# Layer 0's expert outputs fetched with an accumulating DMA, and a new order around the convolution

## The chip, the cores and the metric

The kernel runs on one core of a Trainium2 chip. A core has TensorE (PE), VectorE (DVE), ScalarE (ACT), GpSimd (POOL) and the DMA queue SP. Each has its own instruction stream and waits for the others on semaphores. The metric is the device time of one execution in microseconds (us).

## The reference

Two layers over x of shape (16, 16, 16, 128), that is 4096 tokens of 128 channels, f32:

```python
x = x + L0_conv(ln(x))                       # attention along rows, 8 heads
t = t + L0_ffn(ln(t))                        # 8 experts, top 2 of each token
x = x + conv3x3(ln(x), kernel, groups=8) + bias
t = t + L1_ffn(ln(t))                        # 8 experts, top 1, GELU

def L0_ffn(x):                               # Wg, W1, W2
    top_logits, top_idx = top_k(x @ Wg, 2)
    combine = sum(one_hot(top_idx) * softmax(top_logits))
    return sum(combine[:, e] * (silu(x @ W1[e]) @ W2[e]) for e in range(8))
```

## The kernel before

The tokens lie in two halves of 16 tiles of 128. The residual `X` (128 x 2 x 16 x 128, f32) stays in SBUF from the first load to layer 1's experts. Each engine's stream is written out by hand; an order that several engines must share is the list `TURNS` (lines 59 to 69), which gives each transposition through the two PSUM banks `p_t` its place, and the engine that empties the bank.

Layer 0's expert loop (L528 to L548 on GpSimd, L714 on TensorE) takes 71 tiles of 128 slots. GpSimd gathers the rows of a tile, TensorE multiplies, VectorE scales (L1374), and SP stores the result in the DRAM tensor `by_slot`. A token has two slots there, its first and its second choice.

The stretch that the change is in follows. GpSimd waits for the last store (L394), then issues 64 indirect fetches (`fetch_choices`, L510), 128 rows of 512 B each: for each half s, group g of four tiles, tile and choice k, from `by_slot` into `ws`. VectorE waits for a group's four fetches of one choice (L1401, L1403) and adds them to `X` (L1402, L1404), then takes the statistics of the layer norm (L1081). `variances`, ScalarE's square root (L859), `scales` and `apply` (L1116 on VectorE, L869 on ScalarE) normalise the group. TensorE turns it ("CT", L585), ScalarE writes it into the padded image `xpad_hi` (L938), and VectorE the rest of its rounding into `xpad_lo` (L1412). The convolution (s, b) of a quarter of a half is 27 matmuls of 128 x 512 (L705), and needs the groups b and b + 1. ScalarE takes the result with the bias (L945), TensorE turns it back ("CO"), VectorE adds it to `X` (L1418) and takes the statistics for layer 1's experts. Then the tokens are turned ("RT1") and the router's logits computed (L663).

Layer 1's experts need both halves: the ranks (L672), the tables (`places`, `tables`), the normalised rows in DRAM (SP, L449), which wait for the weights of the softmax (L1161), which wait for ScalarE's exponentials (L913). ScalarE normalises 16 tiles of a half for layer 1's experts in one go (L869). Then the loop of 39 tiles runs; in it GpSimd both gathers (L535) and writes results (L542), and VectorE's L1376 does what L1374 does in layer 0.

SP, in order: stores of layer 0's loop, the residual of half 0 (after convolution (0, 3)), then, after the last fetch, layer 1's weights, then the residual of half 1.

Of the kernel before, what the change touches and what calls it, by code (L numbers as in the profile page):

```python
# [44 lines left out]
def tiles_of(layer):  # L45
# [16 lines left out]
    + [group for g in range(4) for group in (("OT", 0, g, "D"), ("ETV", 1, 2 * g, "A"), ("ETV", 1, 2 * g + 1, "A"))]  # L62
    + [("RT0", 0, 0, "D")] + [("OT", 1, g, "A") for g in range(4)]
    + [("RT0", 0, 1, "D")] + [("RT0", 0, g, "A") for g in (2, 3)] + [("RT0", 1, g, "A") for g in range(4)]
    + [("CT", 0, g, "D") for g in range(3)] + [("CO", 0, 0, "D"), ("CT", 0, 3, "D")]
    + [("CO", 0, 1, "D"), ("CO", 0, 2, "D"), ("CT", 1, 0, "D"), ("CO", 0, 3, "D")] + [("RT1", 0, g, "A") for g in range(4)]
    + [("CT", 1, 1, "D"), ("CT", 1, 2, "D"), ("CO", 1, 0, "D"), ("RT1", 1, 0, "A"), ("CT", 1, 3, "D")]
    + [("CO", 1, 1, "D"), ("RT1", 1, 1, "A"), ("CO", 1, 2, "D"), ("RT1", 1, 2, "A"), ("CO", 1, 3, "D"), ("RT1", 1, 3, "A")]
)
# [8 lines left out]
def program(nc, x, w_qkv, w_out, b_out, Wg, W1a, W2a, conv_k, conv_b, Ws, bs, W1b, b1, W2b, b2, out):  # L78
    with ExitStack() as ctx:
# [3 lines left out]
        def sem(name):  # L83
            return ctx.enter_context(nc.semaphore(name))
# [9 lines left out]
        ws = sb("ws", [P, 6, NT, P])  # L94
        Q, K, V = 0, 1, 2
        O = K
        YA, YB, CO = 0, 2, 4
        RT = 0
        XNC = 5
        hidden = sb("hidden", [P, 2 * RING, FF])  # L100
# [121 lines left out]
        pairs_used, exp_tab_ready = sem("pairs_used"), sem("exp_tab_ready")  # L222
        y_loaded = [[sem(f"y_loaded{s}_{g}") for g in range(4)] for s in range(HALVES)]
        y2_loaded = [[sem(f"y2_loaded{s}_{g}") for g in range(4)] for s in range(HALVES)]
        y_added = sem("y_added")
        conv_done, co_ready = sem("conv_done"), sem("co_ready")
        src_ready, to_ready, wt_ready = sem("src_ready"), sem("to_ready"), sem("wt_ready")
        xg_loaded = [sem(f"xg_loaded{u}") for u in range(UNROLL)]
# [68 lines left out]
        def last_in_space(n):  # L297

            return max((i for i in NORMS.values() if i < n and space(i) == space(n)), default=None)

        def normal(stage, s):

            if stage.startswith("conv"):
                return (spare, ws[:, XNC, :, :])[s]
            return xd[:, s * NT:(s + 1) * NT, 0:P]

        def parts_before(who, n):

            return sum(len(norm_parts(who, stage)) for (stage, _), i in NORMS.items() if i < n)

        def wait_normal(eng, stage, s, g):
            if (stage, s) not in NORMS:
# [157 lines left out]
        def _(pool):  # L470
# [32 lines left out]
                wait_all_normal(pool, stage, s)  # L503
                pool.tensor_tensor(X[:, s, :, :], X[:, s, :, :], bias[:, None, :].to_broadcast([P, NT, P]), ALU.add).then_inc(biased, 1)

            def fetch_choices(s, g):

                for t in range(4 * g, 4 * g + 4):
                    for k, loaded in enumerate((y_loaded, y2_loaded)):
                        pool.indirect_dma_start(  # L510
                            out=ws[:, (YA, YB)[k] + s, t, :], out_offset=None, in_=by_slot,
                            in_offset=bass.IndirectOffsetOnAxis(ap=pos_i[:, 0, k, NT * s + t:NT * s + t + 1], axis=0)).then_inc(loaded[s][g], 16)

            def clear_padding():
                for xp in (xpad_hi, xpad_lo):
# [51 lines left out]
            pool.wait_ge(exp_tab_ready, 1)  # L567
            clear_padding()
            wait_outputs(pool, 0)
            for s in range(HALVES):  # L570
                for g in range(4):
                    fetch_choices(s, g)
            number(1)
            mixture(1)

# [2 lines left out]
        def _(pe):  # L578
# [9 lines left out]
            def turn_half(stage, s, norm, g):  # L588
                wait_normal(pe, norm, s, g)
                turn(stage, s, g, [normal(norm, s)[:, 4 * g + i, :] for i in range(4)])  # L590
# [119 lines left out]
            def turn_back(s, b):  # L710
                pe.wait_ge(co_ready, 4 * s + b + 1)
                turn("CO", s, b, [ws[:, CO, 4 * b + i, :] for i in range(4)])
# [93 lines left out]
            turn_half("CT", 0, "conv", 1)  # L806
            convolve(0, 0)
            turn_half("CT", 0, "conv", 2)
            turn_back(0, 0)
            convolve(0, 1)  # L810
            turn_half("CT", 0, "conv", 3)
            turn_back(0, 1)
            convolve(0, 2)
            convolve(0, 3)
            turn_back(0, 2)
            turn_half("CT", 1, "conv", 0)
            turn_back(0, 3)
            for g in range(4):
                turn_tokens(1, 0, g)
# [2 lines left out]
            turn_half("CT", 1, "conv", 1)  # L822
            convolve(1, 0)
            turn_half("CT", 1, "conv", 2)
            turn_back(1, 0)
            turn_tokens(1, 1, 0)
            convolve(1, 1)
            turn_half("CT", 1, "conv", 3)
            turn_back(1, 1)
            convolve(1, 2)  # L830
            turn_tokens(1, 1, 1)
            logits(1, 1, 0)
            convolve(1, 3)
# [12 lines left out]
        def _(act):  # L846
# [30 lines left out]
            def turned_tokens(l, s, groups=range(4)):  # L877
                turned_half(f"RT{l}", s, ws[:, RT + s, :, :], groups)
# [151 lines left out]
            def prepare(s, g):  # L1030
                root(f"conv{g}", s)
                normalise(f"conv{g}", s)

            for g in range(4):
                prepare(0, g)
                pad(0, g)
                if g:
                    take_convolved(0, g - 1)
            prepare(1, 0)
            take_convolved(0, 3)  # L1040
            pad(1, 0)
            turned_tokens(1, 0)
            root("ffn1", 0)
            normalise("ffn1", 0)
            prepare(1, 1)
            pad(1, 1)
            take_convolved(1, 0)
            prepare(1, 2)
            pad(1, 2)
            turned_tokens(1, 1, (0,))  # L1050
            take_convolved(1, 1)
            prepare(1, 3)
            pad(1, 3)
            take_convolved(1, 2)
            turned_tokens(1, 1, (1,))
            take_convolved(1, 3)
            turned_tokens(1, 1, (2, 3))
            root("ffn1", 1)
            normalise("ffn1", 1)
            exp_gap(1, 0)  # L1060
            exp_gap(1, 1)
# [6 lines left out]
        def _(v):  # L1068
# [16 lines left out]
            def variances(stage, s, eps):  # L1085

                n = NORMS[stage, s]
                if last_in_space(n) is not None:
                    v.wait_ge(xn_ready["A"], parts_before("A", last_in_space(n) + 1))
                tiles = norm_tiles(stage)  # L1090
                st, a = stats[:, space(n), tiles, :], [ln[:, space(n), i, tiles] for i in range(7)]
                me, mo, m2e, m2o = (st[:, :, i] for i in (1, 4, 2, 5))
                v.tensor_tensor(a[0], me, mo, ALU.add)
                v.tensor_tensor(a[2], m2e, m2o, ALU.add)
                then(v.tensor_tensor(a[1], me, mo, ALU.subtract))

                then(v.tensor_tensor(a[1], a[1], a[1], ALU.mult))
                then(v.tensor_scalar(a[1], a[1], 0.25, eps, ALU.mult, ALU.add))
                v.scalar_tensor_tensor(a[3], a[2], 1.0 / P, a[1], ALU.mult, ALU.add).then_inc(var_ready, 1)
# [297 lines left out]

            def add_choices(s, g):

                xs = X[:, s, 4 * g:4 * g + 4, :]  # L1400
                v.wait_ge(y_loaded[s][g], 4 * 16)  # L1401
                then(v.tensor_tensor(xs, xs, ws[:, YA + s, 4 * g:4 * g + 4, :], ALU.add))  # L1402
                v.wait_ge(y2_loaded[s][g], 4 * 16)  # L1403
                v.tensor_tensor(xs, xs, ws[:, YB + s, 4 * g:4 * g + 4, :], ALU.add).then_inc(y_added, 1)  # L1404
                v.wait_ge(y_added, 4 * s + g + 1)
                statistics(f"conv{g}", s, g)

            def pad(s, g):
# [23 lines left out]
            for g in range(4):  # L1432
                prepare(0, g)
                pad(0, g)
                if g >= 2:
                    add_convolved(0, g - 2)
                    convolved_statistics(0, g - 2)
            prepare(1, 0)
            add_convolved(0, 2)
            convolved_statistics(0, 2)  # L1440
            pad(1, 0)
            add_convolved(0, 3)
            convolved_statistics(0, 3)
            variances("ffn1", 0, 1e-5)
            scales("ffn1", 0)
            prepare(1, 1)
# [37 lines left out]
```

## Time and profile before

| | us |
|---|---|
| median of 3 runs | 652.17 (650.31 to 654.46) |
| profiled execution | 649.78 |
| its span, first to last instruction | 648.0 |
| busy in the span: PE, DVE, ACT, POOL | 449.8, 283.7, 287.8, 247.1 |

The page of the profile gives each engine's busy time and the costliest groups of instructions; times in the timeline count from the start of the span. The end of a matmul is modelled, its start is recorded. A releaser "remote" or "another core or an unknown queue" means that the profile didn't find what ended the wait.

### The profile page before, as it was taken

Reading aid. Unit: us, or ns where it says so; the run is one execution under the profiler, and the core shown is the slowest. Engines: PE = TensorE matmul, PEld = TensorE weight load, DVE = VectorE, ACT = ScalarE, POOL = GpSimd, SP = SyncE. Lnnn points to the kernel's source line nnn. Section 1 sums busy time; section 2 is a strip of 40 time slices with the busy share of each in tenths; the row PEclk is TensorE's granted clock in tenths of the full one; section 3 lists DMA queues with packets and bytes.
Section 4 is the critical chain, followed back from the end, with each engine's and each line's share of the span. In section 5 each row is a group of like instructions: output and inputs, shape, how many; then the busy total and the mean of one; then the engine's idle time right before and its main releaser. Section 6 shows DMA issues by size and latency. Waiting matters only on the chain.

```text
span 648.0 us, 11068 instructions
## 1 busy us (share of the span) xinstructions
PE 449.8 (69%) x2935; PEld 386.7 (60%) x2935; DVE 283.7 (44%) x1054; ACT 287.8 (44%) x714; POOL 247.1 (38%) x257
## 2 busy tenths in 40 slices
PE   4699994659999999960410068756964777768882
PEld 2365884659999999960300055645764666657672
DVE  6975658844444444432400034544165333334421
ACT  3384659516666676741100012522062564446541
POOL 2520000653544444527777500000003565656542
PEclk9799996559999999995575557978875798898867
DMA  6700000302222222221111100480037212221210
GB/s 201 215 2 0 1 2 1 131 22 59 65 65 71 64 65 69 63 43 53 54 53 53 45 0 1 71 254 1 0 66 132 73 56 56 57 60 49 56 42 4
DMA packets 46397, 38.47 MB, mean 59 GB/s; under 512 B 7085, under 2 KB 41146, under 8 KB 46112
## 3 DMA queue, kind: packets, MB, share of 16 engines
q1 hardware_dynamic: 38928, 21.94, 12.5%
q0 software_dynamic: 7440, 16.19, 9.7%
q8 instruction: 13, 0.21, 0.1%
q14 instruction: 16, 0.13, 0.1%
HBM read 24.99 MB, written 13.57 MB: 59 GB/s over the span
## 4 chain that ended last, share of the span: by engine, by line
PE 48%; another core or an unknown queue 14%; DVE 13%; DMA 7%; issue 7%; POOL 4%; ACT 4%; DVEq 1%; POOLq 1%; ACTq 0%; SPq 0%
PE bank L735 13%; PE bank L726 12%; PE bank L705 9%; DMA xg<-rows,src 4%; PE bank L585 4%; PE bank L629 2%; PE bank L719 2%; POOL ws L510 2%; DMA rows<-xd 2%; PE bank L597 2%; DVE stats L1081 1%; PE bank L642 1%; ACT xd L869 1%; PE bank L663 1%
## 5 line engine op out<-in xcount | busy, mean ns | idle before, releaser
L535 POOL DMA_INDIRECT xg<-rows,src x110 | 107.4, 976 | 96.1 <-issue 36.0
L735 PE MATMUL bank<-ws,hidden 128*128 128x128 f32 x880 | 126.1, 288 | 0.0
L726 PE MATMUL bank<-xgT,hidden 128*128 128x128 f32 x880 | 124.0, 287 | 0.3 <-ACT hidden L975 0.3
L726 PEld LDWEIGHTS bank<-xgT,hidden 128*128 128x128 f32 x880 | 114.5, 203 | 0.7 <-issue 0.7
L735 PEld LDWEIGHTS bank<-ws,hidden 128*128 128x128 f32 x880 | 111.2, 198 | 3.6
L526 POOL TENSOR_TENSOR xpad_lo<-xpad_lo,signed_id 128x576 fp32r<-128x576 f32 (+1 forms) x12 | 20.3, 1693 | 199.5 <-DVE xpad_lo L1207 199.5
L975 ACT ACTIVATE hidden<-w 128x512 f32 x110 | 70.6, 642 | 4.3 <-issue 2.6
L510 POOL DMA_INDIRECT ws<-by_slot,pos_i x64 | 60.6, 947 | 29.2 <-issue 19.2
L960 ACT ACTIVATE hidden<-bank,b_cols 128x128 f32<-128x128 f32 x156 | 44.9, 379 | 57.0 <-PE bank L726 30.7
L965 ACT ACTIVATE hidden<-bank 128x512 f32<-128x512 f32 x71 | 42.4, 597 | 43.8 <-issue 24.8
L1374 DVE TENSOR_SCALAR y<-bank,wt 128x128 f32<-128x128 f32 x71 | 24.9, 351 | 80.6 <-PE bank L735 67.1
L585 PE MATMUL bank<-ident,hidden 128*128 128x128 f32 x16 | 3.9, 393 | 80.7 <-DVE hidden L1116 80.7
L542 POOL DMA_INDIRECT result<-y,to x39 | 40.0, 1025 | 46.7 <-DVE to L1383 17.7
L945 ACT ACTIVATE ws<-bank,convb_col 128x512 f32<-128x512 f32 x8 | 5.5, 687 | 117.0 <-PE bank L705 58.5
L719 PE MATMUL bank<-ident,xg 128*128 128x128 f32 x110 | 34.2, 311 | 32.6 <-DMA xg<-rows,src 30.6
L585 PEld LDWEIGHTS bank<-ident,hidden 128*128 128x128 f32 x16 | 2.6, 198 | 82.1 <-DVE hidden L1116 63.8
L1365 DVE COPY ws<-w 128x512 f32 x110 | 50.5, 459 | 0.9 <-issue 0.8
L1376 DVE SCALAR_TENSOR_TENSOR y<-bank,wt,kept 128x128 f32<-128x128 f32 x39 | 13.7, 350 | 79.3 <-remote 44.7
L969 ACT ACTIVATE xgT<-bank 128x128 f32<-128x128 f32 x110 | 31.1, 283 | 28.0 <-PE bank L719 27.9
L719 PEld LDWEIGHTS bank<-ident,xg 128*128 128x128 f32 x110 | 16.4, 149 | 39.8 <-DMA xg<-rows,src 28.6
L1106 DVE RECIPROCAL ln<-ln 128x4 f32<-128x4 f32 (+2 forms) x15 | 3.1, 204 | 72.0 <-ACT ln L859 71.8
L705 PE MATMUL bank<-xpad_hi,conv_hi 128*128 128x512 f32 x72 | 28.6, 565 | 5.6 <-DVE xpad_lo L1412 5.6
(167 smaller groups left out, 735.0 us busy)
## 6 DMA issues: line engine op xcount, KB each, us to landing
w<-in_L_ffn_W SPq DMA_DIRECT2D x16, 512.0 KB, 6.2
by_slot<-y SPq DMA_DIRECT2D x71, 64.0 KB
rows<-xd SPq DMA_DIRECT2D x4, 1040.0 KB, 6.9
X<-in_x SPq DMA_DIRECT2D x8, 256.0 KB, 4.8
rows<-X SPq DMA_DIRECT2D x2, 1024.0 KB, 8.1
xg<-rows,src POOLq DMA_INDIRECT x110
ws<-by_slot,pos_i POOLq DMA_INDIRECT x64, 2.5
result<-y,to POOLq DMA_INDIRECT x39
```

The source lines that it names most:

```text
L510: pool.indirect_dma_start(out=ws[:, (YA, YB)[k] + s, t, :], out_offset=None, in_=by_slot, in_offset=bass.IndirectOffsetOnAxis(ap=pos_i[:, ...
L535: pool.indirect_dma_start(out=xg[t.u][:, 0:ROWS[l]], out_offset=None, in_=rows[l], in_offset=bass.IndirectOffsetOnAxis(ap=src[t.u][:, 0:1] ...
L542: pool.indirect_dma_start(out=result, out_offset=bass.IndirectOffsetOnAxis(ap=to[t.u][:, 0:1], axis=0), in_=y[t.u][:, :], in_offset=None, ...
L585: ins = pe.transpose(p_t[n % 2][:, i * P:(i + 1) * P], tile, ident[:, :])
L705: ins = pe.matmul(p_conv[b][:, :], cw[:, tap, :], xp[:, 4 * b + dw:4 * b + dw + 4, :, dh:dh + NT], start=(n == 0), stop=(n == 3 * TAPS - 1))
L719: pe.transpose(p_x[t.r][:, 0:P], xg[t.u][:, 0:P], ident[:, :]).then_inc(xgT_done, 1)
L726: ins = pe.matmul(to_, w1_tile[t.r][:, k * P:(k + 1) * P], xgT[t.r][:, :], start=True, stop=True)
L735: ins = pe.matmul(p_y[t.r][:, 0:P], hT[t.r][:, k * P:(k + 1) * P], w2_tile[t.r][:, k, :], start=(k == 0 and not l), stop=(k == FC - 1))
L960: ins = act.activation(hT[t.r][:, r], p_h[t.r][:, r], ACT.Gelu, bias=b1_cols[:, k, bass.ds(expert(t), 1)])
L965: act.activation(hT[t.r][:, :], p_h[t.r][:, :], ACT.Silu).then_inc(h_ready, 1)
L975: act.activation(w1_tile[t.r][:, :].rearrange("p (k c) -> p k c", k=FC), w1[:, :, at], ACT.Copy).then_inc(w1_ready, 1)
L1365: ins = v.tensor_copy(w2_tile[t.r], w2[:, :, at])
```

## The change

The 64 fetches write into `X` itself with an addition in the DMA instead of into `ws`; VectorE's 16 adds go. GpSimd issues the first choices of the next group between the two of a group, and waits for a group's first four fetches before its second four. Beside that the order around the convolution is new: TensorE turns a result back one convolution later, ScalarE takes results one group later and normalises half 0 for layer 1's experts after all convolutions, and VectorE adds the first results after all four groups of half 0.

```diff
-    + [("CT", 0, g, "D") for g in range(3)] + [("CO", 0, 0, "D"), ("CT", 0, 3, "D")]
-    + [("CO", 0, 1, "D"), ("CO", 0, 2, "D"), ("CT", 1, 0, "D"), ("CO", 0, 3, "D")] + [("RT1", 0, g, "A") for g in range(4)]
+    + [("CT", 0, g, "D") for g in range(4)] + [("CO", 0, 0, "D"), ("CO", 0, 1, "D")]
+    + [("CT", 1, 0, "D"), ("CO", 0, 2, "D"), ("CO", 0, 3, "D")] + [("RT1", 0, g, "A") for g in range(4)]
...
-            def fetch_choices(s, g):
-
+            def fetch_choices(k, s, g):
+
+                loaded = (y_loaded, y2_loaded)[k]
+                if k:
+                    pool.wait_ge(y_loaded[s][g], 4 * 16)
                 for t in range(4 * g, 4 * g + 4):
-                    for k, loaded in enumerate((y_loaded, y2_loaded)):
-                        pool.indirect_dma_start(
-                            out=ws[:, (YA, YB)[k] + s, t, :], out_offset=None, in_=by_slot,
-                            in_offset=bass.IndirectOffsetOnAxis(ap=pos_i[:, 0, k, NT * s + t:NT * s + t + 1], axis=0)).then_inc(loaded[s][g], 16)
+                    pool.indirect_dma_start(
+                        out=X[:, s, t, :], out_offset=None, in_=by_slot,
+                        in_offset=bass.IndirectOffsetOnAxis(ap=pos_i[:, 0, k, NT * s + t:NT * s + t + 1], axis=0),
+                        compute_op=ALU.add).then_inc(loaded[s][g], 16)
...
-            for s in range(HALVES):
-                for g in range(4):
-                    fetch_choices(s, g)
+            groups = [(s, g) for s in range(HALVES) for g in range(4)]
+            fetch_choices(0, *groups[0])
+            for n, group in enumerate(groups):
+                if n + 1 < len(groups):
+                    fetch_choices(0, *groups[n + 1])
+                fetch_choices(1, *group)
...
             turn_half("CT", 0, "conv", 2)
-            turn_back(0, 0)
             convolve(0, 1)
             turn_half("CT", 0, "conv", 3)
+            turn_back(0, 0)
+            convolve(0, 2)
             turn_back(0, 1)
-            convolve(0, 2)
             convolve(0, 3)
+            turn_half("CT", 1, "conv", 0)
             turn_back(0, 2)
-            turn_half("CT", 1, "conv", 0)
             turn_back(0, 3)
...
             turn_half("CT", 1, "conv", 2)
+            convolve(1, 1)
             turn_back(1, 0)
             turn_tokens(1, 1, 0)
-            convolve(1, 1)
             turn_half("CT", 1, "conv", 3)
+            convolve(1, 2)
             turn_back(1, 1)
-            convolve(1, 2)
             turn_tokens(1, 1, 1)
...
-                if g:
-                    take_convolved(0, g - 1)
+                if g >= 2:
+                    take_convolved(0, g - 2)
             prepare(1, 0)
+            take_convolved(0, 2)
             take_convolved(0, 3)
...
             root("ffn1", 0)
-            normalise("ffn1", 0)
             prepare(1, 1)
...
             root("ffn1", 1)
+            normalise("ffn1", 0)
             normalise("ffn1", 1)
...
             def add_choices(s, g):
 
-                xs = X[:, s, 4 * g:4 * g + 4, :]
-                v.wait_ge(y_loaded[s][g], 4 * 16)
-                then(v.tensor_tensor(xs, xs, ws[:, YA + s, 4 * g:4 * g + 4, :], ALU.add))
                 v.wait_ge(y2_loaded[s][g], 4 * 16)
-                v.tensor_tensor(xs, xs, ws[:, YB + s, 4 * g:4 * g + 4, :], ALU.add).then_inc(y_added, 1)
-                v.wait_ge(y_added, 4 * s + g + 1)
                 statistics(f"conv{g}", s, g)
...
                 pad(0, g)
-                if g >= 2:
-                    add_convolved(0, g - 2)
-                    convolved_statistics(0, g - 2)
+            add_convolved(0, 0)
+            convolved_statistics(0, 0)
             prepare(1, 0)
-            add_convolved(0, 2)
-            convolved_statistics(0, 2)
+            add_convolved(0, 1)
+            convolved_statistics(0, 1)
             pad(1, 0)
-            add_convolved(0, 3)
-            convolved_statistics(0, 3)
+            for b in (2, 3):
+                add_convolved(0, b)
+                convolved_statistics(0, b)
```

The rest of the diff is bookkeeping of semaphores and of the order in which the norms are applied.

## Rows read from the trace of the kernel before

**Rows 1.** Busy time by stretch: length, each engine's busy us (instructions), clock, DMA share, GB/s
```profile
289.00:369.00 80.00, 10.83 (x35) 7.66 (x35) 12.58 (x46) 3.37 (x8) 60.59 (x64) 0.57 0.18 52
```

**Rows 2.** Timeline of GpSimd, first and last fetch: start, length, engine, line, operation [idle before]
```profile
289.20 0.95 POOL L510 DMA_INDIRECT ws<-by_slot,pos_i  x1 [9.97 <-DMA by_slot<-y]
...
368.08 0.94 POOL L510 DMA_INDIRECT ws<-by_slot,pos_i  x1 [0.30 <-issue]
```

**Rows 3.** Timeline: end of convolution (0, 0), and ScalarE's next two of L945
```profile
323.72 2.48 PE L705 MATMUL bank<-xpad_hi,conv_lo 128*128 128x512 f32 x9
...
375.25 0.69 ACT L945 ACTIVATE ws<-bank,convb_col 128x512 f32<-128x512 f32 x1 [58.46 <-remote]
...
389.73 0.69 ACT L945 ACTIVATE ws<-bank,convb_col 128x512 f32<-128x512 f32 x1 [10.32 <-PE bank L705]
```

**Rows 4.** Chain that ended last, in order of time, 285 to 510 us: start, length, what
```profile
306.78 2.19 DMA ws<-by_slot,pos_i
...
380.18 9.52 PE bank L705 x27
...
391.93 0.65 PE bank L585 x4
...
393.98 16.43 PE bank L705 x54
...
417.11 6.26 ACT xd L869 x16
...
427.45 8.36 PE bank L705 x27
...
441.92 7.83 PE bank L705 x27
...
454.14 8.58 PE bank L705 x27
...
463.95 7.07 PE bank L705 x27
```

**Rows 5.** Timeline of layer 1's expert loop, 594 to 605 us
```profile
594.63 1.01 POOL L542 DMA_INDIRECT result<-y,to  x1 [2.09 <-DVE src L1380]
...
599.30 1.16 PE L735 MATMUL bank<-ws,hidden 128*128 128x128 f32 x8
...
601.23 0.98 POOL L535 DMA_INDIRECT xg<-rows,src  x1 [0.30 <-issue]
...
603.41 0.35 DVE L1376 SCALAR_TENSOR_TENSOR y<-bank,wt,kept 128x128 f32<-128x128 f32 x1 [5.73 <-remote]
```

**Rows 6.** Instructions by line: count, busy us, mean ns, idle before and its releasers
```profile
L510 POOL DMA_INDIRECT ws<-by_slot,pos_i x64 | 60.6, 947 | 29.2 <-issue 19.2 <-DMA by_slot<-y 10.0
...
L542 POOL DMA_INDIRECT result<-y,to x39 | 40.0, 1025 | 46.7 <-DVE to L1383 17.7 <-DVE src L1380 16.3 <-issue 7.9
...
L1374 DVE TENSOR_SCALAR y<-bank,wt 128x128 f32<-128x128 f32 x71 | 24.9, 351 | 80.6 <-PE bank L735 67.1 <-issue 13.4
...
L1376 DVE SCALAR_TENSOR_TENSOR y<-bank,wt,kept 128x128 f32<-128x128 f32 x39 | 13.7, 350 | 79.3 <-remote 44.7 <-PE bank L735 31.0 <-issue 3.6
...
L1402 DVE TENSOR_TENSOR X<-X,ws 128x512 f32<-128x512 f32 x8 | 5.5, 685 | 16.2 <-DMA ws<-by_slot,pos_i 16.2
```

**Rows 7.** Timeline of the first group's preparation, 288 to 372 us
```profile
301.25 0.87 DVE L1081 BATCH_NORM_STATS2 stats<-X 128x6 f32<-128x128 f32 x4
...
304.94 1.09 PE L585 MATMUL bank<-ident,hidden 128*128 128x128 f32 x4 [18.24 <-DVE hidden L1116]
...
306.06 0.60 ACT L938 ACTIVATE xpad_hi<-bank 128x512 fp32r<-128x512 f32 x1 [1.38 <-PE bank L585]
306.70 0.69 DVE L1412 TENSOR_TENSOR xpad_lo<-bank,xpad_hi 128x512 fp32r<-128x512 f32 x1 [2.29 <-issue]
```

**Rows 8.** Timeline ahead of the storing of layer 1's rows, 455 to 512 us
```profile
484.35 0.51 ACT L913 ACTIVATE lg<-lg 128x128 f32<-128x128 f32 x2
...
486.78 0.41 DVE L1161 TENSOR_REDUCE wsum<-lg 128x32 f32<-128x256 f32 x1
```

More of the change, by code:

```diff
@@ L96, in program @@
         O = K
-        YA, YB, CO = 0, 2, 4
+        CO = 4
         RT = 0
@@ L224, in program @@
         y2_loaded = [[sem(f"y2_loaded{s}_{g}") for g in range(4)] for s in range(HALVES)]
-        y_added = sem("y_added")
         conv_done, co_ready = sem("conv_done"), sem("co_ready")
@@ L299, in last_in_space @@
             return max((i for i in NORMS.values() if i < n and space(i) == space(n)), default=None)
+        APPLIED = sorted(NORMS, key=lambda norm: (norm[0] == "ffn1", NORMS[norm]))
         def normal(stage, s):
@@ L307, in parts_before @@
         def parts_before(who, n):
-            return sum(len(norm_parts(who, stage)) for (stage, _), i in NORMS.items() if i < n)
+            norm, = (norm for norm, i in NORMS.items() if i == n)
+            return sum(len(norm_parts(who, stage)) for stage, _ in APPLIED[:APPLIED.index(norm)])
         def wait_normal(eng, stage, s, g):
@@ L1043, in _ @@
             root("ffn1", 0)
-            normalise("ffn1", 0)
             prepare(1, 1)
             pad(1, 1)
-            take_convolved(1, 0)
             prepare(1, 2)
             pad(1, 2)
+            take_convolved(1, 0)
             turned_tokens(1, 1, (0,))
-            take_convolved(1, 1)
             prepare(1, 3)
             pad(1, 3)
+            take_convolved(1, 1)
+            turned_tokens(1, 1, (1,))
             take_convolved(1, 2)
-            turned_tokens(1, 1, (1,))
+            turned_tokens(1, 1, (2,))
             take_convolved(1, 3)
-            turned_tokens(1, 1, (2, 3))
+            turned_tokens(1, 1, (3,))
             root("ffn1", 1)
+            normalise("ffn1", 0)
             normalise("ffn1", 1)
@@ L1087, in variances @@
                 n = NORMS[stage, s]
-                if last_in_space(n) is not None:
-                    v.wait_ge(xn_ready["A"], parts_before("A", last_in_space(n) + 1))
+                last = last_in_space(n)
+                if last is not None:
+                    stage_before, = (norm[0] for norm, i in NORMS.items() if i == last)
+                    v.wait_ge(xn_ready["A"], parts_before("A", last) + len(norm_parts("A", stage_before)))
                 tiles = norm_tiles(stage)
```

## Prediction

> **What bounds the kernel now.** I read the busy time by stretch first, then the timeline of GpSimd, then the waits and the chain that ended last. Layer 0's expert loop ends at about 288 us. After it GpSimd issues 64 indirect fetches in one unbroken row, the first at 289.20 us, the last from 368.08 to 369.02 us [rows 2]: 63 steps of 1.25 us, each a busy 0.95 us and 0.30 us between. In that stretch GpSimd is busy for 60.6 of 80 us and TensorE for 10.8 [rows 1]. The reader might conclude that the fetches are the bound, as a group of eight fetches takes 10 us and a convolution of 27 matmuls only 7 to 9.5 us. They are not the whole of it. Convolution (0, 0) issues its last matmuls from 323.72 us and by the profile ends at 326.20 us, but ScalarE, which waits for its end alone, starts L945 at 375.25 us, 49.05 us later. The next convolution ends at 380.18 + 9.52 = 389.70 us, and L945 follows at 389.73 us [rows 3, 4]. The fetched data isn't what is late: 32 of the 64 fetches, all of half 0, had landed by 289.2 + 31 x 1.25 + 2.2 = 330 us.
>
> The same sign stands in layer 1's expert loop. There GpSimd issues six indirect DMAs in an unbroken row, from 594.63 to 601.23 + 0.98 = 602.21 us; matmuls of L735 end at 600.46 us, and VectorE's L1376, which waits for them, starts at 603.41 us: 2.95 us after the matmuls and 1.20 us after the last issue [rows 5]. L1376 has 44.7 us of such waits that the profile can't name; L1374, the same step in layer 0's loop, where GpSimd pauses between two issues, has none listed [rows 6]. So the traces say: while GpSimd issues indirect DMAs without a pause, TensorE's report that it is done comes late, as a rule only after the last of them. Why is not shown. After the fetches it came 375.2 - 369.0 = 6.2 us late. From there everything is serial: seven convolutions between 380.18 and 471.02 us, 57.8 us of matmuls and 33.0 us of gaps [rows 4].
>
> **The change part by part.**
>
> GpSimd's chain. It still has 64 issues and 8 groups. New is a wait for a group's first four fetches before its second four; four other issues stand between, 4 x 1.25 = 5.0 us, and a fetch has landed 2.19 us after its issue starts [rows 4]. So the wait costs nothing unless landing more than doubles; behind it on GpSimd stand only the later fetches and the numbering of layer 1, which is not needed for 100 us. The row of issues stays unbroken. The first group is complete with issue 12 instead of 8 (+5 us), the last with issue 64 as before.
>
> Price of an accumulating issue: no row shows one. Bounds: the plain fetch, 0.947 us, below, since nothing is left out of it (so no gain); above, as if a row were fetched and put back by two issues, L510 and L542, 0.947 + 1.025 = 1.97 us [rows 6]. I take 0.95, the plain fetch, the row with the same shape and addresses. Each 0.1 us more moves the end of the chain by 6.3 us; the upper end by 64.5 us.
>
> VectorE's adds. 16 adds of 0.69 us go (8 of L1402 and 8 of L1404), 11 us of VectorE [rows 6]. In the stall VectorE waits, and after it the adds lie beside convolutions; only those of group (1, 1) stand on the chain, and they are within my rounding there. So I take 0 for them.
>
> The new order, after the stall. I assume that the late report recurs: in the new order the convolution (0, 0) runs once two groups are prepared, in the middle of the fetches: the second group is complete with issue 20, 289.2 + 19 x 1.25 + 2.2 = 315.1 us, and prepared 6.1 us after that [rows 7], at 321.3 us; the next thing that needs a report of TensorE is the turning of group (0, 2), and then ScalarE and VectorE stand still until 375.2 us. Then, with 0.65, 0.60 and 0.69 us for turning, taking and padding a group [rows 4, 7]:
> - Convolution (0, 1) starts at 375.2 + 0.60 + 0.69 + 0.1 = 376.6 us instead of 380.2: -3.6.
> - Between (0, 1) and (0, 2) the statistics are done ahead; the gap is 0.65 + 0.60 + 0.69 + 0.1 = 2.0 us instead of 393.98 - 389.70 = 4.3: -2.3.
> - Between (0, 3) and (1, 0) the gap was 427.45 - 410.41 = 17.0 us, with 6.26 us of ScalarE's normalising for layer 1's experts in it [rows 4], which the change moves to the end. What is late next is VectorE, which must add the last two images before it prepares (1, 1); I put the gap at 12: -5.0.
> - Between (1, 0) and (1, 1) 6.1 us become 2.0: -4.1.
> - Between (1, 1) and (1, 2) it turns for the worse. VectorE's order still has the adding of image (1, 0) ahead of preparing (1, 3), and TensorE now turns that image back only after convolution (1, 1). The row is 0.65 (back), 0.7 (add), 0.87 (statistics), and a group's whole preparation, 301.25 to 307.39 us = 6.1 us [rows 7], 8.4 us instead of 4.4: +4.0.
> - Between (1, 2) and (1, 3) the turning back, the add, the turning of the tokens and their logits now stand in line, about 3.4 instead of 1.2 us: +2.2.
> Sum -8.8 us.
>
> The moved normalising. Its 6.26 us now run at the end, ahead of the exponentials that VectorE's weights wait for. Those ended at 484.86 us and L1161 took them at 486.78 us [rows 8], so 1.9 us are covered: +4.3 us, and the storing of the rows and the first gather go with it. Residual storing and the load of layer 1's weights (SP waits for the last fetch and for image (0, 3)) come a few us earlier and end long before they are needed.
>
> Sum: -8.8 + 4.3 = -4.5 us. The profiled execution was 649.8 us (span 648.0 and 1.8 around it), so 645.3 us by it; the median of the runs shown is 2.4 us over it, so I forecast **648 us**. About 1% is what a measurement here can tell from no change.
>
> **The rivals.**
>
> A, the late report doesn't recur, or comes within a few us as in layer 1's loop. For it: in the same row of issues the report of the first turned group, at 304.94 + 1.09 = 306.03 us, came at once, ScalarE took it at 306.06 us [rows 7]; TensorE now has other work queued behind the first convolution; and if an accumulating fetch lands more than 5 us after its issue, GpSimd pauses at each of the new waits. Against it: the fetches follow each other as before, and convolutions run beside them as before. Then the convolutions follow the fetches: (0, 0) starts at 321.3 us; four of 8.25 us (57.8 / 7) with three gaps of 2.0 end at 360.3; the gap of 12 and (1, 0), 2.0, (1, 1) end at 390.8; 8.4, (1, 2), 3.4, (1, 3) end at 419.1 us, against 471.0: -51.9 + 4.3 = -47.6, **605 us**. With reports up to 5 us late for five steps it is 628. The last group, prepared at 376.3 us and needed at 399, isn't the bound; an issue may take 1.3 us before it is.
>
> B, the other side: the accumulating issue is dearer while the late report recurs. The add must read its destination too, so an issue prepares three accesses for a row where the plain fetch prepares two, and may take half as long again: 1.42 us, a chain 63 x 0.47 = 29.8 us longer, the report at 405 us, and all behind it: **678 us**; at the upper bound 712. It decides from 0.07 us per issue: from there the 4.5 us are gone. For it: no row says that the add is free, and L542, whose list of addresses is on the writing side, is 8% dearer than L510 [rows 6]. Against it: the DMA engines are busy for 0.18 of the time in the stretch [rows 1], so the adding itself has room. The Trainium skill bears on this: "Collectives: The Full Stack", section "The bandwidth ceiling: the fold count and why AG ≠ RS ≠ AR", says that a DMA that adds is slower than one that copies not for the arithmetic but because it reads two sources, with two read descriptors per chunk instead of one. No row of the trace shows such a DMA; with three descriptors for two, the sum would be that of this rival.
>
> C, the change doesn't do what it says: two accumulations of a row overlap and one is lost. The new wait excludes it, and it would cost no time.
>
> **How the numbers follow.** Forecast (report late, issue about as dear as now, 644 to 655): 0.36. A (600 to 630): 0.34. B (655 to 712): 0.27. C and the rest 0.03. The likeliest is 648 us, its own range 642 to 655. The range over the cases leaves out the lowest tail of A and the upper part of B: 598 to 682 us. Faster by over 1% (under 645.6): A and a small part of the forecast, 0.41; within 1%: 0.28; slower: 0.31.
>
> **What would show it.** In the changed kernel's timeline: GpSimd's issues with their length and the pauses at the new waits; the gap between the last matmul of convolution (0, 0) and the next ScalarE instruction, about 45 us if the forecast holds, under 6 if A does; the gaps between convolutions, 2, 2, 12, 2, 8 and 3 us; ScalarE's 32 normalising steps in one row before the exponentials, and VectorE's wait there. The prediction is wrong if the report comes in time, or if the issue is much longer than 0.95 us.

## The result, and the profile after

| | us |
|---|---|
| before, median of 10 runs beside it | 651.56 (649.46 to 654.46) |
| after, median of 10 runs | 628.55 (626.04 to 632.00) |
| ratio | 0.965, 95% interval 0.963 to 0.968 |
| profiled execution after, its span | 628.25, 626.5 |

The changed kernel is 23 us faster; I had forecast no change, 648 us. The forecast rested on two things, and the first views to read are those that answer to them.

GpSimd's row of fetches first: the timeline, first and last issue, and the groups by line of the changed kernel (L510 became L514, L1376 became L1388, and L1091 is the statistics that now wait for the fetches).

```profile
289.23 1.60 POOL L514 DMA_INDIRECT X<-by_slot,pos_i  x1 [9.99 <-DMA by_slot<-y]
...
405.68 1.54 POOL L514 DMA_INDIRECT X<-by_slot,pos_i  x1 [0.30 <-issue]
```

```profile
L514 POOL DMA_INDIRECT X<-by_slot,pos_i x64 | 98.8, 1544 | 29.2 <-issue 19.2 <-DMA by_slot<-y 10.0
...
L1091 DVE BATCH_NORM_STATS2 stats<-X 128x6 f32<-128x128 f32 x128 | 27.6, 279 | 68.3 <-DMA X<-by_slot,pos_i 65.7 <-DMA X<-in_x 2.3
...
L1388 DVE SCALAR_TENSOR_TENSOR y<-bank,wt,kept 128x128 f32<-128x128 f32 x39 | 13.7, 350 | 80.5 <-remote 43.6 <-PE bank L743 32.4 <-issue 4.4
```

An accumulating issue takes 1.54 us where the plain one took 0.95 [rows 6]; the pause behind it is still 0.30, so issues start 1.85 us apart instead of 1.25, and the last starts at 405.68 instead of 368.08 us [rows 2]. GpSimd's idle time has the same 29.2 us as before and no entry for a fetch: the new waits never stopped it. VectorE now waits 65.7 us for fetches.

Now the handshake that was 49 us late in the kernel before [rows 3]. The timeline of the same place, with the turning of group (0, 2) that stands behind the convolution on TensorE:

```profile
339.92 2.49 PE L713 MATMUL bank<-xpad_hi,conv_lo 128*128 128x512 f32 x9
...
345.82 1.08 PE L593 MATMUL bank<-ident,hidden 128*128 128x128 f32 x4 [3.41 <-DVE hidden L1128]
...
346.94 0.60 ACT L946 ACTIVATE xpad_hi<-bank 128x512 fp32r<-128x512 f32 x1 [1.22 <-PE bank L593]
347.44 0.68 ACT L953 ACTIVATE ws<-bank,convb_col 128x512 f32<-128x512 f32 x1
```

ScalarE starts 0.04 us after TensorE has turned the group. What it had waited for was group (0, 2)'s data, not a report. The late report is gone although GpSimd's row is as unbroken as before.

The chain that ended last, to be read beside [rows 4]:

```profile
383.47 7.99 DMA X<-by_slot,pos_i
...
397.71 9.11 PE bank L713 x27
408.74 7.22 PE bank L713 x27
...
423.97 9.51 PE bank L713 x27
...
436.14 7.09 PE bank L713 x27
...
450.34 12.30 ACT xd L877 x32
...
466.23 13.30 DMA rows<-xd
```

The convolutions now run beside the fetches; the last ends at 443.23 us instead of 471.02. Then ScalarE normalises 32 tiles in one row, and the rows are stored at 466.23 us. In the chain of the kernel before the same store started later:

```profile
488.51 12.39 DMA rows<-xd
```

These 488.51 - 466.23 = 22.3 us are the whole gain of the span, 648.0 - 626.5 = 21.5 us. Layer 1's loop is unchanged, with 43.6 us of unnamed waits at L1388 (44.7 before [rows 6]).

### The profile page after: what moved, and what is told of

The parts are those of the page before. It is cut to its first block, busy times and chain, and to the rows that moved or that the text cites. A ratio compares the mean times of both kernels' runs of the same rounds, so it can differ in the third digit from the quotient of the medians.

```text
span 626.5 us, 11044 instructions
## 1 busy us (share of the span) xinstructions
PE 452.2 (72%) x2935; PEld 388.9 (62%) x2935; DVE 273.7 (44%) x1038; ACT 287.1 (46%) x714; POOL 285.7 (46%) x257
## 4 chain that ended last, share of the span: by engine, by line
PE 47%; POOL 14%; DVE 10%; DMA 9%; issue 8%; ACT 4%; another core or an unknown queue 4%; ACTq 0%; POOLq 0%; DVEq 0%; SPq 0%
PE bank L743 14%; POOL X L514 13%; PE bank L734 12%; PE bank L713 5%; DMA xg<-rows,src 5%; PE bank L593 4%; PE bank L637 2%; PE bank L727 2%; DMA rows<-xd 2%; ACT xd L877 2%; PE bank L605 2%; PE bank L671 2%; DMA X<-by_slot,pos_i 1%; PE bank L650 1%
## 5 line engine op out<-in xcount | busy, mean ns | idle before, releaser
L514 POOL DMA_INDIRECT X<-by_slot,pos_i x64 | 98.8, 1544 | 29.2 <-issue 19.2
L1091 DVE BATCH_NORM_STATS2 stats<-X 128x6 f32<-128x128 f32 x128 | 27.6, 279 | 68.3 <-DMA X<-by_slot,pos_i 65.7
L1388 DVE SCALAR_TENSOR_TENSOR y<-bank,wt,kept 128x128 f32<-128x128 f32 x39 | 13.7, 350 | 80.5 <-remote 43.6
L867 ACT ACTIVATE ln<-ln 128x4 f32<-128x4 f32 (+2 forms) x15 | 3.1, 206 | 99.1 <-DVE ln L1111 99.1
```

The source lines that it names most:

```text
L514: pool.indirect_dma_start(out=X[:, s, t, :], out_offset=None, in_=by_slot, in_offset=bass.IndirectOffsetOnAxis(ap=pos_i[:, 0, k, NT * s + ...
```

## The experiments

Three theories stood for the vanished report. SPACING: it is late only while indirect issues follow each other too closely. KIND: only plain fetches make it late. ORDER: the new order avoids it. Times stand beside the kernel before in the same batch (651.9 to 652.6 us).

**The two halves of the change.** `order_only` is the changed kernel with the fetches and adds of the kernel before:

```diff
-                        out=X[:, s, t, :], ... compute_op=ALU.add)
+                        out=ws[:, (YA, YB)[k] + s, t, :], ...)
+                then(v.tensor_tensor(xs, xs, ws[:, YA + s, 4 * g:4 * g + 4, :], ALU.add))
+                v.tensor_tensor(xs, xs, ws[:, YB + s, 4 * g:4 * g + 4, :], ALU.add)
```

> The new order alone: plain fetches (both choices of a tile in turn, as in the kernel before) into a buffer, and VectorE adds. Theory ORDER (TensorE's report after convolution (0, 0) came in time because of the new order): ScalarE follows convolution (0, 0) within 6 us, the fetches end near 369 us, the convolutions follow one another from about 321 us, and the time is 600 to 610 us. Theories SPACING (the report is late only while indirect issues follow each other every 1.25 us) and KIND (only plain fetches make it late): ScalarE waits until about 375 us, the chain is the one I forecast, 640 to 650 us.

`acc_only` is the kernel before with the fetches of the changed kernel and without the adds.

> The accumulating fetches alone, in the order of the kernel before. Theory ORDER: the report is late until the last fetch, which ends near 406 us, and everything behind it moves by 36 us: about 686 us. Theories SPACING and KIND: ScalarE follows convolution (0, 0) within 6 us, groups are complete every 14.8 us as in the changed kernel, and the time is 625 to 640 us.

Measured: the order alone 652.77 us, ratio 1.001 (0.999 to 1.003); the accumulation alone 620.79 us, 0.954 (0.952 to 0.957). ORDER fell: the order alone keeps the late report, and the order takes some 8 us back from the 31 that the accumulation gives. The 620.79 us lie under the 625 to 640 I had put for SPACING and KIND. The timeline of `order_only`, VectorE's three small steps, then TensorE's turning and ScalarE's next step:

```profile
329.82 0.16 DVE L1104 TENSOR_TENSOR ln<-ln 128x4 f32<-128x4 f32 x1 [3.19 <-remote]
331.21 0.17 DVE L1105 TENSOR_SCALAR ln<-ln 128x4 f32<-128x4 f32 x1 [1.23 <-DVE ln L1104]
332.61 0.16 DVE L1106 SCALAR_TENSOR_TENSOR ln<-ln 128x4 f32<-128x4 f32 x1 [1.23 <-issue]
...
340.34 1.11 PE L588 MATMUL bank<-ident,hidden 128*128 128x128 f32 x4 [10.17 <-issue]
381.61 0.60 ACT L941 ACTIVATE xpad_hi<-bank 128x512 fp32r<-128x512 f32 x1 [43.23 <-remote]
```

It isn't TensorE's report alone. From some 27 issues on VectorE waits 1.23 us for its own last step, and at 340 us TensorE's report stays away until 381.61, 9 us after the last issue's end. A row of the kernel before, in the same view, had the sign, and I passed over it:

```profile
329.72 0.17 DVE L1098 TENSOR_SCALAR ln<-ln 128x4 f32<-128x4 f32 x1 [1.24 <-DVE ln L1097]
```

**The spacing of plain fetches.** `filler` is the kernel before with work on GpSimd behind each fetch; `filler_small` and `filler_big` have 32 and 512 in the place of 256.

```diff
+        filler = sb("filler", [P, 256])
...
                             in_offset=...).then_inc(loaded[s][g], 16)
+                        pool.memset(filler[:, :], 0.0).then_inc(filled, 1)
+                        pool.wait_ge(filled, 2 * (NT * s + t) + k + 1)
```

> The kernel before, with a memset of 128x256 on GpSimd behind each of the 64 plain fetches, and a wait for it, so that the fetches start some 1.8 us apart instead of 1.25. Theory SPACING: the report comes in time, a group is complete every 14 to 15 us, 625 to 640 us. Theories KIND and ORDER: the report comes only after the last fetch, now near 404 us, and the time is about 685 us.

> The filler cut to 128x32: some 1.35 to 1.4 us between the starts of two plain fetches, where 1.25 stalls and 1.55 doesn't. If the bound on the spacing lies below 1.4 us: 600 to 606 us, a little under the larger filler because the last group lands some 10 us earlier. If it lies above: the report is late until some 380 us, 640 to 660 us; between, part of the reports late, 610 to 640 us.

> The filler of 128x512 behind each plain fetch: some 1.8 to 1.9 us between the starts of two, the spacing of the accumulating fetches. If spacing is all there is, the time is that of the accumulating fetches in the old order (620.8 us) and up to 2 us more for VectorE's adds that are on the path with each group's end: 617 to 625 us. If the accumulating fetch costs beyond its longer issue (its later landing, its two reads): 605 to 615 us.

The filler of 256 came out shorter than I had put it, 1.58 us instead of 1.8 from one fetch to the next. The mean distance is that from the first to the last of the 64 issues, divided by 63:

| mean distance, us | kernel | us | ratio |
|---|---|---|---|
| 1.25 | before | 652 | 1 |
| 1.40 | `filler_small` | 618.93 | 0.950 (0.946 to 0.953) |
| 1.58 | `filler` | 607.38 | 0.934 (0.931 to 0.937) |
| 1.78 | `filler_big` | 614.70 | 0.941 (0.936 to 0.946) |
| 1.85 | `acc_only` | 620.79 | 0.954 (0.952 to 0.957) |

KIND fell: plain fetches 1.58 us apart are free of the late report, and faster than the accumulating ones. Wider spacing than that only costs. By its time `filler_big` lies in my second case (605 to 615), in which the accumulating fetch costs beyond its longer issue. But the 6.1 us to `acc_only` can't be put down to the adding: `acc_only` also issues its fetches in another order. Its chain waits for group (1, 1), which is complete with the 52nd issue there and with the 48th in `filler_big`:

```profile
385.33 7.40 DMA X<-by_slot,pos_i
```

What the adding costs beyond the longer issue is so not shown. At 1.40 us part of the handshakes are late. ScalarE's L948 behind convolutions (0, 0), (0, 1) and (0, 3) in `filler_small`:

```profile
330.79 0.69 ACT L948 ACTIVATE ws<-bank,convb_col 128x512 f32<-128x512 f32 x1 [10.62 <-PE bank L708]
...
349.44 0.69 ACT L948 ACTIVATE ws<-bank,convb_col 128x512 f32<-128x512 f32 x1 [14.72 <-remote]
...
382.39 0.69 ACT L948 ACTIVATE ws<-bank,convb_col 128x512 f32<-128x512 f32 x1 [16.37 <-remote]
```

The first wait is mostly the convolution's own length: it ends at 330.0 us by the profile, and ScalarE follows 0.8 us later, after some 28 issues, where in `filler` it follows in 0.03. The other two convolutions end at 344.2 and 370.5 us, 5.3 and 11.8 us ahead of ScalarE, the last until 2.2 us after the last issue's end. A report 5 us late or more comes only after some 38 issues here; at 1.25 us VectorE's waits begin after some 27.

**Breaks in the row.** `pause` makes GpSimd wait behind every eight fetches for their landing, `pause_once` behind the 32nd alone, `wait_each` ahead of every fetch for a count reached long before.

```diff
                 for g in range(4):
                     fetch_choices(s, g)
+                    pool.wait_ge(y2_loaded[s][g], 4 * 16)      # pause
+                pool.wait_ge(y2_loaded[s][3], 4 * 16)          # pause_once
```

> The kernel before, with GpSimd waiting for the landing of each group of eight plain fetches before the next group: the row of 64 becomes eight rows of eight with some 2.5 us between, 369 + 20 = 389 us for the last. If a pause is enough to let TensorE's report through, ScalarE follows convolution (0, 0) within 13 us and the time is 610 to 630 us. If the pauses are not enough (KIND, ORDER): the report comes behind the last fetch, about 389 + 6 us, and the time is about 670 us.

> The kernel before with one pause in the row of 64 plain fetches: GpSimd waits behind the 32nd for its landing, some 2.5 us. In the run with the new order alone, VectorE's own steps began to take 1.2 us instead of 0.2 after about 27 issues, and TensorE's report stayed away after 37. Theory BACKLOG (each issue 1.25 us after the last leaves something undone that piles up, and that a pause lets drain): the first 32 issues pile up to near the limit, the pause at 331 us brings the report of convolution (0, 0), and the second row delays later reports by less: 615 to 640 us. Theory UNBROKEN (a report passes only when the row has a gap, with no memory): the report of convolution (0, 0) at 331 us, the next only behind the last fetch at about 372 us: 640 to 650 us.

> The kernel before with a wait on GpSimd ahead of each plain fetch for a count that was reached long before, so it never stops there. Theory SPACING: the fetches still start about 1.25 us apart, the report is late as before, within 1% of the kernel before (645 to 658 us). Rival WAIT (any wait between two indirect issues lets the reports through; the filler, the pause and the accumulating fetches all brought waits): 605 to 615 us.

Measured: `pause` 609.79 us, 0.934 (0.930 to 0.938); `pause_once` 652.27, 1.001 (0.999 to 1.004); `wait_each` 652.57, 1.001 (0.999 to 1.003). The timelines of `pause` (the break ahead of the second group, and ScalarE behind convolution (0, 0)) and of `pause_once` (its break, and ScalarE at the same place):

```profile
303.23 1.34 POOL L510 DMA_INDIRECT ws<-by_slot,pos_i  x1 [1.90 <-DMA ws<-by_slot,pos_i]
...
330.82 0.69 ACT L946 ACTIVATE ws<-bank,convb_col 128x512 f32<-128x512 f32 x1 [9.94 <-PE bank L706]
```

```profile
332.45 0.95 POOL L510 DMA_INDIRECT ws<-by_slot,pos_i  x1 [1.85 <-DMA ws<-by_slot,pos_i]
...
376.79 0.69 ACT L946 ACTIVATE ws<-bank,convb_col 128x512 f32<-128x512 f32 x1 [58.55 <-remote]
```

These two breaks are equally long. `pause` has six of this kind and, ahead of the last group, one of 5.41 us, while the residual is being stored. Its handshakes are prompt but for one of TensorE's, 2.9 us late where ScalarE waits for it:

```profile
372.84 0.60 ACT L850 ACTIVATE ws<-bank 128x512 f32<-128x512 f32 x1 [3.68 <-remote]
...
377.68 0.94 POOL L510 DMA_INDIRECT ws<-by_slot,pos_i  x1 [5.41 <-DMA ws<-by_slot,pos_i]
```

One break, behind 32 issues, doesn't bring the report of convolution (0, 0). So it isn't an unbroken row that makes reports late, and a break doesn't let the next one through. What the runs agree on is the mean distance over many issues: in `pause` 1.45 us over the first 56 and 1.50 over all, in `pause_once` 1.28. That fits something that piles up with each issue and drains between them. I had expected of BACKLOG that the single break brings the report, and 615 to 640 us. It did neither, so if something piles up, 1.85 us drain too little of it. UNBROKEN, whose time would have been near, fell by the same missing report. A wait as such does nothing.

**What it goes by.** `half_rows` fetches rows of 256 B instead of 512, `half_parts` rows for 64 of 128 partitions; both leave out part of layer 0's expert outputs, as their expectations say.

```diff
-   out=ws[:, (YA, YB)[k] + s, t, :], in_=by_slot
+   out=ws[:, (YA, YB)[k] + s, t, 0:P // 2], in_=by_slot.rearrange("r (a c) -> (r a) c", a=2)   # half_rows
+   out=ws[0:P // 2, (YA, YB)[k] + s, t, :], in_=by_slot                                        # half_parts
```

> The kernel before with each fetch bringing rows of half the length (256 bytes, at other addresses): half of what layer 0's experts gave is left out and the rest belongs to other tokens. The issues, their number of rows and their reports stay as they are. If the bytes pile up at 1.25 us per fetch: the report of convolution (0, 0) comes in time, 605 to 620 us. If the issues, rows or reports of the fetches do: the report is late by about 49 us as before, 645 to 657 us.

> The kernel before with each fetch bringing rows to 64 of the 128 partitions, so that the outputs of layer 0's experts for half of the tokens are left out. Half the rows and half the bytes per issue, the same number of issues. If rows pile up: the report of convolution (0, 0) comes in time, 600 to 620 us, even where a shorter issue brings the fetches closer together. If what piles up goes by the issue: late as before until the last fetch, 630 to 657 us depending on how much shorter the row of issues becomes.

One timing each: 649.61 and 653.55 us, with issues 1.27 and 1.21 us apart. ScalarE behind convolution (0, 0), first in `half_rows`, then in `half_parts`:

```profile
374.08 0.69 ACT L945 ACTIVATE ws<-bank,convb_col 128x512 f32<-128x512 f32 x1 [56.56 <-remote]
```

```profile
377.53 0.69 ACT L945 ACTIVATE ws<-bank,convb_col 128x512 f32<-128x512 f32 x1 [55.66 <-remote]
```

Late as before: both reports are 46 us late. In `half_parts`, with the shortest distance of all, VectorE waits for its own steps even earlier, after some 21 issues instead of 27:

```profile
317.30 0.73 DVE L1116 TENSOR_SCALAR hidden<-X,ln 128x128 f32<-128x128 f32 x2 [1.21 <-DVE ln L1107]
```

In `half_rows`, where three of the first 27 issues are followed after 1.75 us, VectorE's steps are still prompt after 28. Whether shorter rows also put the start off a little isn't shown, but neither halved bytes nor halved rows free the report. It goes by the issue, or by something that each issue brings along whatever its size; the 16 counts with which every fetch reports its landing, for one, were the same in all runs.

**The order and the moved normalising.** `order_filler` is `order_only` with the filler of 256; `norm_back` and `store_late` change one step of the changed kernel:

```diff
             root("ffn1", 0)
+            normalise("ffn1", 0)              # norm_back; its place at the end goes
...
-            store_residual(0)                 # store_late
             sp.wait_ge(y2_loaded[1][3], 4 * 16)
             load_experts(1, W1b, W2b)
+            store_residual(0)
```

> The new order with plain fetches, VectorE's adds and the filler of 128x256: against the filler in the old order (607.4 us) it shows what the new order is worth once nothing is late. By the terms of my forecast (gaps -8.8, moved normalising +4.3): about 603 us. By the two runs with accumulating fetches (628.5 with the new order, 620.8 with the old): about 615 us.

> The changed kernel with ScalarE's normalising of half 0 for layer 1's experts put back to its old place, ahead of preparing group (1, 1). If the move costs at the end what my forecast put for it (4.3 us) and nothing is gained between the convolutions, because the fetches set their pace there: 624 us. If the normalising now delays group (1, 1), as it did in the kernel before: 628 us or more.

> The changed kernel with SyncE's store of the residual of half 0 moved behind the last fetch and the loading of layer 1's weights. In the changed kernel the fetch issued at 383.5 us, while that store begins, lands 7.99 us later, where the median is 3.2. If the store holds the fetches up: that landing is near 3.2 us, group (1, 1) is complete 4.8 us earlier, convolution (1, 0) starts as much earlier: about 624 us. If the landing stays long for another reason, or another wait takes its place: 627 to 630 us.

Measured: `order_filler` 611.81 us, 0.941 (0.937 to 0.944), against 0.934 (0.931 to 0.937) for `filler`: with nothing late the new order costs about 4 us. `norm_back` 626.13 us, 0.961 (0.958 to 0.963), beside 0.965 (0.963 to 0.968) for the changed kernel: some 2 us, at the edge of what can be told. `store_late` 629.21 us, 0.966 (0.963 to 0.970): nothing. There the busy time by stretch (changed kernel, then `store_late`; the number ahead of the last is the share of the DMA engines) shows that the store did collide with the fetches:

```profile
384.00:392.00 8.00, 5.21 (x44) 4.91 (x42) 2.17 (x13) 1.79 (x4) 6.78 (x5) 0.80 1.01 170
```

```profile
384.00:392.00 8.00, 6.95 (x48) 6.70 (x48) 5.46 (x27) 3.31 (x8) 6.48 (x6) 0.80 0.27 33
```

And the timeline of `store_late` shows where the gain went:

```profile
387.86 0.86 DVE L1091 BATCH_NORM_STATS2 stats<-X 128x6 f32<-128x128 f32 x4
...
402.50 0.88 DVE L1091 BATCH_NORM_STATS2 stats<-X 128x6 f32<-128x128 f32 x4 [6.06 <-DMA X<-by_slot,pos_i]
```

Counted from the first fetch (290.30 us there, 289.23 in the changed kernel), group (1, 1) comes 97.6 instead of 102.4 us after it, 4.9 us earlier. But convolution (1, 1) waits for group (1, 2), whose fetches GpSimd issues no sooner: VectorE now waits 6.06 us for them instead of 1.17.

**Layer 1's loop, and the fastest version.** `loop_filler` puts a filler of 256 behind each gather and scatter of layer 1 as well; `norm_mid` is `filler` with ScalarE's normalising of half 0 moved behind the padding of group (1, 1).

```diff
+                        if l:                                        # loop_filler, twice
+                            pool.memset(filler_g[:, :], 0.0).then_inc(filler_g_set, 1)
+                            t.wait(pool, filler_g_set)
...
             root("ffn1", 0)
-            normalise("ffn1", 0)                                     # norm_mid
             prepare(1, 1)
             pad(1, 1)
+            normalise("ffn1", 0)
```

> The filler of 128x256 behind the 64 fetches, and one also behind each gather and each scatter of layer 1's expert loop, where GpSimd issues two indirect DMAs a tile. If the waits of that loop that the profile cannot name (some 44 us of them at VectorE's step that takes the experts' result) have the same cause, spacing the issues frees them: 585 to 600 us. If they have another cause, or GpSimd itself sets the pace of that loop: 607 to 620 us.

> The filler of 128x256 in the kernel before (607.4 us), with ScalarE's normalising of half 0 for layer 1's experts moved behind the padding of group (1, 1), where ScalarE waits for convolution (1, 0). If its 6.26 us stood on the path: 601 us. If something else is late next between convolutions (0, 3) and (1, 0), or the pace of the reports binds: 605 to 608 us.

`loop_filler`: 655.54 us, 1.005 (1.003 to 1.007), 48 us over `filler`. Its by-line view of the step L1388 (there L1389) and its chain:

```profile
L1389 DVE SCALAR_TENSOR_TENSOR y<-bank,wt,kept 128x128 f32<-128x128 f32 x39 | 13.7, 351 | 124.3 <-PE bank L748 120.9 <-issue 3.4
```

```profile
446.82 12.31 DMA rows<-xd
...
477.75 1.03 POOL result L550
...
482.26 1.00 POOL result L550
...
486.76 1.01 POOL result L550
```

The unnamed waits are gone, but GpSimd now takes 4.5 us for a tile and sets the pace of the loop. Each of my cases had one of these, and both had a time at least 35 us too short; the loop has no room for spacing. The chain reaches the store of the rows at 446.82 us, `filler`'s at 446.43; the whole loss lies behind it.

`norm_mid`: 604.44 us, 0.926 (0.924 to 0.929), the fastest, 24 us under the changed kernel, and between my two cases. In the chains of `filler` and then `norm_mid`, the adding of a convolved image behind (0, 3), and what follows up to convolution (1, 0):

```profile
367.90 0.70 DVE X L1421
...
374.13 6.26 ACT xd L872 x16
...
384.48 9.44 PE bank L708 x27
```

```profile
368.64 0.70 DVE X L1426
...
374.74 0.70 DVE X L1410
...
382.23 9.50 PE bank L711 x27
```

From the first to the last row 16.6 us became 13.6: of the 6.26 us 3.0 are gained, and VectorE's add of group (1, 1) is late next, as my forecast had supposed for this gap.

## Why the prediction was wrong

**What bounds the kernel now.** That the late report sets the time, and not the fetched data, was right: take it away by spacing, breaks or longer issues, and 31 to 45 us go with it. The reading of its condition was wrong, twice. I had "while GpSimd issues indirect DMAs without a pause"; an unbroken row of longer issues has no late report, a broken row can have one, and what decides is the mean distance of the issues: 1.28 us is late, 1.40 late in part, 1.45 to 1.50 prompt but for one report, 1.58 prompt. And I had it as TensorE's report alone, while VectorE's own steps were already 1.23 us late.

**The step that failed** is "I assume that the late report recurs". With the order alone it did; with issues 1.85 us apart it could not. I held the price of an issue (rival B) and the late report (rival A) for independent, one a loss and one a gain. They are one: the dearer issue spaces the issues out, and spacing alone keeps reports prompt. The two causes that I named for A were not it. With TensorE's other work behind the first convolution, but plain fetches, the report stayed late (`order_only`), and GpSimd never paused at the new waits.

**The price of an issue** was mis-sized: 0.95 taken, 1.54 measured, inside my bounds of 0.947 to 1.97 and a little over rival B's 1.42. The Trainium skill's page "Collectives: The Full Stack", section "The bandwidth ceiling: the fold count and why AG ≠ RS ≠ AR", says that a DMA that adds reads two sources. The trace doesn't show that this is the reason here. What it shows is that the same megabytes go in other packets, changed kernel first, then before:

```profile
DMA packets 53565, 38.47 MB, mean 61 GB/s; under 512 B 7085, under 2 KB 49338, under 8 KB 53280
```

```profile
DMA packets 46397, 38.47 MB, mean 59 GB/s; under 512 B 7085, under 2 KB 41146, under 8 KB 46112
```

There are 8192 more packets under 2 KB and 1024 fewer above, that is, for each of the 64 fetches, 128 of 512 B, one per row, in the place of 16 of 4 KB. More packets alone don't make reports late either: the kernel with eight times as many per fetch is the prompt one.

**Putting A and B together** from my own numbers would have served: A gives 605 us as long as an issue takes up to 1.3 us, and 63 x (1.54 - 1.3) = 15 us more make 620, against a median of 628.55. The margin of 1.3 us was too wide. I had worked it out for the last group, but earlier groups are needed sooner. By my own sums group (1, 1), complete with issue 52 at 355.2 us, is prepared at 361.3 and needed at 372.3, 11 us to spare. Issues 0.59 us longer make it 51 x 0.59 = 30 us later, 19 us too late, and the 52nd fetch landed after 7.99 us instead of 2.2, 6 us more. That gives 605 + 19 + 6 = 630 us, and the chain does go through this fetch. That A's other sum, with reports up to 5 us late, gives 628 is chance, as no report was late.

**The wait on GpSimd at 0** and **the adds at 0** held as far as the runs go: GpSimd never stopped at the new waits, and `filler_big`, with the adds, isn't slower than `acc_only`, without them, though these two differ in the fetches as well.

**The new order, -8.8.** Where the report stays late, the order alone gives +0.9 us in the median. In its chain the gaps came near what I wrote: 1.9 between (0, 1) and (0, 2) (forecast 2.0), 14.9 ahead of (1, 0) (12), 1.9 (2.0), 9.5 (8.4), 2.7 (3.4). What I missed most is its report, 9.1 us after the last issue's end instead of 6.2, and the gap ahead of (1, 0), 2.9 us over the forecast. From the start of the last issue to the end of convolution (1, 3) it takes 98.4 us where the kernel before took 102.9, so -4.5 instead of -8.8.

**The moved normalising, +4.3.** The end of convolution (1, 3) and the store of the rows, in the chains of `acc_only` and then `norm_back`:

```profile
436.70 7.07 PE bank L711 x27
...
459.73 12.32 DMA rows<-xd
```

```profile
437.84 7.07 PE bank L713 x27
...
464.73 12.65 DMA rows<-xd
```

From the one to the other it is 16.0 us in `acc_only` (17.5 before), 19.8 in `norm_back`, 23.0 in the changed kernel. The normalising costs 3.2 of that, a little less than I had; the rest of the new order costs 3.8 more at that end, which I had not put there.

**Layer 1's loop**, read as the same sign: spacing its issues removed the unnamed waits, which speaks for it; that they are the same mechanism isn't shown, since a slower GpSimd gives every step there more time.

What stays open: whether something does pile up with each issue, what it is, and where. Rows and bytes are excluded by one run each, packets and the kind of fetch by the runs above; no run here tells more.

## What to carry to other kernels

Look at the distance from one indirect issue to the next, not only at the engine's busy time: 64 of them 1.25 us apart held up the handshakes of other engines at a cost of some 45 us, and some 0.3 us of useless work behind each gained 7%. A dearer operation can be the better one when its cheaper form comes too fast for the rest; so when two rivals of a forecast concern the same operation, work out what they do together. And a change that bundles two edits is worth splitting: here one of them gave 31 us and the other took 8 back.

## What the runs showed of the hardware that was not expected

- An indirect DMA that accumulates in SBUF costs GpSimd 1.54 us per 128 rows of 512 B instead of 0.95, and lands 3.2 us after its issue instead of 2.5 (medians). Its data go in 128 packets of 512 B instead of 16 of 4 KB.
- With plain indirect issues 1.25 us apart, handshakes slow down after about 27 issues, VectorE's own to 1.23 us, and TensorE's reports stay away until 3 to 9 us after the last. A break of some 1.85 us every eight issues prevents all but one late report of 2.9 us, one after 32 changes nothing, and at 1.58 us none is late.
- A store of 1 MB from SBUF took the DMA engines whole for 8 us (share 1.01) and delayed a fetch's landing to 7.99 us.
